# Refinement of layer 1: the order of two VectorE operations, mask and copy of the forward rows

**Profiler page.** One profiled execution on the slowest core, in us unless ns is written; L12 is line 12 of the kernel. 1 busy time (PEld: TensorE's weight loads), 2 busy tenths in 40 slices (PEclk: granted clock), 3 DMA queues, 4 the chain that ended last, 5 costly groups with the idle time before them and its releaser, 6 DMA issues. The chain is left out here.

```text
span 3524.0 us, 65875 instructions
## 1 busy us (share of the span) xinstructions
PE 3093.8 (88%) x24560; PEld 1946.3 (55%) x24560; DVE 2690.0 (76%) x4431; ACT 1639.6 (47%) x2872; POOL 2342.5 (66%) x1288
## 2 busy tenths in 40 slices
PE   3899999999999999999997765788628999999997
PEld 2455565555555655555554664666525555556552
DVE  1899989999999999999996773878446667665661
ACT  6445455454454554544431221778015544544551
POOL 1789989899899998998996000545024556655554
PEclk9999999999999999999999887999769999999998
DMA  6456455564554655544443799635833667767657
GB/s 144 96 133 149 117 147 128 125 154 123 130 147 119 154 130 134 141 113 113 121 116 81 280 218 221 165 112 142 147 101 100 153 163 184 178 165 184 170 134 192
DMA packets 626796, 513.03 MB, mean 146 GB/s; under 512 B 110848, under 2 KB 522304, under 8 KB 625728
## 3 DMA queue, kind: packets, MB, share of 16 engines
q1 hardware_dynamic: 578352, 472.47, 54.7%
q10 hardware_dynamic: 48144, 36.57, 3.5%
HBM read 258.27 MB, written 71.30 MB: 94 GB/s over the span
## 5 line engine op out<-in xcount | busy, mean ns | idle before, releaser
L272 POOL TENSOR_TENSOR c_pr<-c_pr 128x1024 f32<-128x1024 f32 x384 | 946.1, 2464 | 92.2 <-DVE c_pr L589 64.5
L489 PE MATMUL c_p<-c_y,w_hi 64*64 64x512 f32 x1024 | 528.4, 617 | 58.8 <-DVE c_pr L589 29.6
L589 DVE SCALAR_TENSOR_TENSOR c_pr<-c_p,b3p,c_x0o 128x512 f32<-128x512 f32 x640 | 474.3, 742 | 85.7 <-PE c_p L492 42.0
L492 PE MATMUL c_p<-c_ys,w_hi 64*64 64x512 f32 x1024 | 528.8, 618 | 0.0
L491 PE MATMUL c_p<-c_ys,w_hi 64*64 64x512 f32 x1024 | 528.8, 618 | 0.0
L490 PE MATMUL c_p<-c_y,w_hi 64*64 64x512 f32 x1024 | 528.7, 618 | 0.0
L598 DVE SCALAR_TENSOR_TENSOR c_py<-c_x0o,c_w,c_py 128x512 f32<-128x512 f32 x640 | 475.6, 743 | 13.7 <-ACT c_py L402 12.9
L1792 PE MATMUL s_pc<-s_gw,s_b 128*128 128x512 f32 x960 | 435.7, 605 | 12.4 <-DMA s_gw<-s_g 10.1
L1290 POOL TENSOR_TENSOR r_out<-r_x,r_out 128x1024 f32<-128x1024 f32 x64 | 154.1, 2407 | 412.5 <-DVE r_out L1359 412.4
L464 PE MATMUL c_pf<-c_th,wf_hi 128*128 128x512 f32 x768 | 356.8, 465 | 6.5 <-DVE c_out L609 5.6
L464 PE MATMUL c_p<-c_xh,w_hi 128*128 128x512 f32 x768 | 335.8, 437 | 10.5 <-POOL c_xl L298 8.8
(11 more groups left out here) (225 smaller groups left out, 7172.5 us busy)
## 6 DMA issues: line engine op xcount, KB each, us to landing
s_gw<-s_g SPq DMA_DIRECT2D x160, 272.0 KB, 5.4
c_x<-in_x_rows_dram SPq DMA_DIRECT2D x256, 160.0 KB, 3.4
c_x0o<-c_x0e SPq DMA_DIRECT2D x256, 130.0 KB, 3.6
c_xc<-in_x_dram SPq DMA_DIRECT2D x128, 256.0 KB, 4.5
c_ys<-c_y SPq DMA_DIRECT2D x256, 128.0 KB, 3.0
c_to<-c_te SPq DMA_DIRECT2D x256, 128.0 KB, 2.5
c_xr<-in_x_dram SPq DMA_DIRECT2D x256, 128.0 KB, 2.8
x<-c_out SPq DMA_DIRECT2D x256, 128.0 KB, 2.4
```

Source lines behind the costliest of these rows:

```text
L272: pool.tensor_tensor(PR[:, 2 * k:2 * k + 2, :], PR[:, 2 * k - 2:2 * k, :], PR[:, 2 * k:2 * k + 2, :], ALU.add).then_inc(add_done, 1)
L489: pe.matmul(a[LO, :], w3[LO, k, LO], Y[LO, m.s, :], **both)
L492: pe.matmul(b[LO, :], w3[UP, k + 1, UP], YS[UP, m.s, :], **both).then_inc(w3_done, 2)
L589: dve.scalar_tensor_tensor(rows(PR[:, k, :] if k < 8 else PL[:, m.s, :]), rows(p3[(9 * m.n + k) % 4][:, :]), t.b3p[:, bass.ds(m.b, 1), k], ...
```

**Starting point.**

| | us |
|---|---|
| median of 3 runs | 3522.3 (3518.74 to 3523.03) |
| the profiled execution's own time | 3525.79 |
| its span | 3524.0 |
| busy: TensorE / VectorE / ScalarE / GpSimd | 3093.8 / 2690.0 / 1639.6 / 2342.5 |
| first mask of the refinement to its last | 2193.8 to 2493.0 |
| busy from 2236 to 2464 us: GpSimd subtraction | 120.6 |
| same: VectorE mask / product by place | 60.7 / 59.8 |
| same: VectorE ZL / copies to T | 33.8 / 33.4 |
| same: ScalarE normalisation / absolute value / ZH | 102.9 / 50.4 / 29.0 |

**Reference program.**

```python
def _L1_conv_ref(x, weights1, refine_weights1):        # x is the normalised input
    x_ht = dht_2d(x)
    out_ht = spectral_pass(x_ht, weights1, size1, size2)          # 32 x 32 modes
    x_reconstructed = idht_2d(out_ht)
    mask = (jnp.abs(x - x_reconstructed) > ERR_TH).astype(x.dtype)
    x_refine = x * mask
    x_refine_ht = dht_2d(x_refine)
    out_ht = out_ht + spectral_pass(x_refine_ht, refine_weights1, size1, size2)
    return idht_2d(out_ht)
...
x = x + _L1_conv_ref(_gn(x), L1_conv_weights1, L1_conv_refine_weights1)
```

**Patch.** In the step of VectorE the block that masks a tile is placed ahead of the block that copies a tile of forward rows to T. The lags stay (mask 3 tiles behind, copy 4), and so do all operations, waits and semaphores.

```diff
                         scales(b + 1, 1 - s)
+                    if at := tile_at(b, s, here, before, q, MASK):
+                        b1, s1, n = at
+                        dve.wait_ge(abs_done, NT * b1 + (n + 1))
+                        dve.scalar_tensor_tensor(pairs(s1, n), halves(pR[n % 2][:, :]), ERR_TH, pairs(s1, n),
+                                                 ALU.is_gt, ALU.mult).then_inc(masked, 1)
                     if at := tile_at(b, s, here, before, q, TO_T):
                         b1, s1, n = at
                         dve.wait_ge(rows_done, NT * b1 + (n + 1))
                         dve.tensor_copy(T[s1].rearrange("p k (h c) -> p k h c", h=2)[:, :, :, CT * n:CT * n + CT],
                                         pT[:, :].rearrange("p (h c k) -> p k h c", h=2, c=CT)).then_inc(t_out, 1)
-                    if at := tile_at(b, s, here, before, q, MASK):
-                        b1, s1, n = at
-                        dve.wait_ge(abs_done, NT * b1 + (n + 1))
-                        dve.scalar_tensor_tensor(pairs(s1, n), halves(pR[n % 2][:, :]), ERR_TH, pairs(s1, n),
-                                                 ALU.is_gt, ALU.mult).then_inc(masked, 1)
```

**After the run.** Change in run time: -0.41%.

The changed kernel took 3509.29 us (median of 14 runs, 3494.20 to 3517.61), the kernel before 3523.82 us beside it (14 runs, 3517.44 to 3530.34). The ratio is 0.9959, with a 95% interval of 0.9948 to 0.9969, so it is faster by 0.41%, 14.5 us.

The account below looks back on a forecast made before the run. No engine was taken as full: a loop through VectorE and TensorE, 4.11 us a tile, bounds layer 1's refinement, a second loop close behind. Gains of 6.4, 2.8 and 0.5 us sum to 9.7, taken as 9: 3513 us, range 3506 to 3520.

Parts of the forecast that it names:

- The copy leaves the loop and hides behind TensorE's reconstruction: Refinement of layer 1: mask and reconstruction start 0.6 us earlier per tile; the copy runs while TensorE computes about 1 us.
- A second loop over GpSimd and ScalarE, 7.98 us for two tiles, takes most of the 0.6 us back: Refinement: product, subtraction, ScalarE's steps, ZL, product two tiles on; limits a tile to about 4.0 us, from 4.11.
- 0.1 us for each of 64 tiles, 6.4 us: Refinement of layer 1: each tile goes from 4.11 to about 4.0 us, taken as 6.4 us over all tiles.
- In the second half of a sample TensorE's own work, 4.03 us a tile, is the bound: Second half of each sample in the refinement: TensorE also has forward columns, so its work of about 4.03 us bounds a tile.
- Refilling after the sample boundaries, 7 x 0.4 = 2.8 us: After each sample boundary the loops refill, and the copy's 0.6 us is gained in full or nearly: 2.8 us.
- 0.5 us in the drain: End of the refinement: two masks no longer hold up TensorE, 2 to 3 us, but weight loads leave 0.5 us.
- Layers 2 and 3 just start earlier: After the refinement: layers 2 and 3 begin sooner, with no gain of their own counted.

**Why the prediction was right, and where its terms were off.**

The main cause: VectorE's copy of forward rows stood between the product and the mask, in a loop that VectorE and TensorE walk once per tile: product by the place factor, copy, mask, TensorE's next reconstruction, next product. It was the longest loop, 4.10 us a tile in the kernel before. With the mask first, the copy runs beside TensorE's reconstruction, and two undisturbed tiles take 7.85 us in place of 8.20. The runs show it in two ways. With the mask ahead only inside the samples the kernel took 3508.22 us against 3519.81, ratio 0.9964, while ahead only in each sample's first step it took 3518.66 us, ratio 0.9993. And with GpSimd's subtraction halved, so that the loop behind it is out of the way, a tile took 4.10 us with the copy ahead and 3.50 us with the mask ahead: 0.60 us less, which is the time from the copy's start to the mask's in the kernel before.

The prediction said 3513 us, 9 us faster, within 3506 to 3520. Measured: 3509.29 us. Point by point:

- *The copy leaves the loop and hides behind TensorE's reconstruction.* Right. From 2236 to 2464 us the product's wait for the reconstruction fell from 11.7 to 0.7 us.
- *A second loop over GpSimd and ScalarE, 7.98 us for two tiles, takes most of the 0.6 us back.* Right: two tiles now take 7.85 us, 3.50 and 4.35, with 8.20 us before. That this loop is what withholds the rest was tested: with its subtraction 1.10 us shorter, the changed order reaches 3.50 us in each tile, and in the old order a tile stays at 4.10 us.
- *0.1 us for each of 64 tiles, 6.4 us.* The sum is near (5.9 us in the mean of two profiles of each kernel), its parts are not. The 39 gaps from one product to the next that are neither behind tiles 4 and 5 of a sample nor at its end gave 8.7 us, 0.22 us each. There are five such gaps to a sample. Undisturbed they took 4.10, 4.10, 4.10, 4.20 and 4.32 us before the change and 3.51, 4.41, 3.50, 4.35 and 3.60 us after it, 0.29 us less each: the two-tile loop alternates short and long, and five gaps hold three short ones, where the estimate took every tile as half of a pair. Pauses of TensorE in some samples (next point) leave 0.22 us of the 0.29.
- *In the second half of a sample TensorE's own work, 4.03 us a tile, is the bound, so a little is gained there as well.* This step failed, because it left out that TensorE can pause. Where it doesn't, the second of the two gaps per sample behind tiles 4 and 5 did shorten, from between 4.08 and 4.31 us to between 3.90 and 3.99 (third to seventh sample). But the 16 gaps together went from 74.0 to 76.7 us in the mean, 2.7 us longer: the eight first ones together grew by 3.9 us and the second ones fell by 1.2. In the first ones TensorE stops for no cause that the profile shows, after 2 of the 32 forward-column matmuls of a step (rows of the changed kernel; 1.67 is the time in which TensorE waits for nothing that the profile shows, its "issue" gap):

```profile
2236.90 0.25 PE L741 MATMUL r_ph<-r_cols,r_t 128*64 128x32 f32 x2
...
2238.82 1.12 PE L741 MATMUL r_ph<-r_cols,r_t 128*64 128x32 f32 x30 [1.67 <-issue]
2239.87 1.81 PE L1072 MATMUL r_pz<-r_w 128*32 128x128 f32 x32
...
2242.36 0.69 DVE L1354 TENSOR_TENSOR r_zl<-r_pz,r_zh 128x512 fp32r<-128x512 f32 x1 [3.02 <-ACT r_zh L1264]
...
2243.30 1.23 DVE L1359 TENSOR_TENSOR r_out<-r_pr,r_place 128x1024 f32<-128x1024 f32 x1 [0.25 <-PE r_pr L1082]
```

  The product at 2243.30 comes 6.91 us after the one before it, and the pause of 1.67 us is only a part of that. Behind it the granted TensorE clock was 0.59 from 2240 to 2241 us and 0.50, the 1.2 GHz level, from 2241 to 2243, and 32 matmuls of the inverse columns took 1.81 us where they take 1.14 at a granted clock of 1.00. In the other profile of the changed kernel the same pause was 1.23 us, the clock stayed at 1.00, and the gap took 5.55 us. From the first product to the last such "issue" gaps at TensorE's matmuls add up to 16.0 and 13.5 us in two profiles of the kernel before, to 20.4 and 20.2 in two of the changed one, and to 25.0 us with the halved subtraction and the mask ahead. The kernels with the faster loop have more of them. What fills them was not tested. The DMA engines were busy for 0.89 of the pause of 1.67 us and for 0.13 of the 2 us behind it, but with the halved subtraction and the mask ahead two pauses of 0.5 us stand where the DMA share is 0.00, so that alone isn't the cause.
- *Refilling after the sample boundaries, 7 x 0.4 = 2.8 us.* Mechanism right, size too small: 3.7 us over the boundaries. An undisturbed one went from 5.56 to 4.72 us: 0.60 us is the copy, as said, and 0.24 us came on top, since VectorE's copy of the finished modes, which waits for TensorE, began 1.74 us after the product in place of 1.98. By itself this was worth little: with the mask ahead in the first step alone, the boundaries gained 3.8 us, of which 1.3 us was left at the end of the stage.
- *0.5 us in the drain, since loads fill the DMA engines.* It was about 1 us: from the last product to the first load of layers 2 and 3 the means are 79.4 us before and 78.3 after.
- *Layers 2 and 3 just start earlier.* The profiles agree: 954.1 us before and 954.3 us after, as means of two. They vary between 949.6 and 959.8 us from one execution to the next, whatever the order.

The stage's own gain, 10.7 us in two profiles of each kernel, lies just under the whole-kernel interval of 10.9 to 18.3 us (3523.82 x 0.0031 to 0.0052) and within that of the same two kernels measured once more, 10.2 to 19.0 us. Whether the rest up to 14.5 us is chance in so few profiles stays open.

No engine was near full before the change: from 2236 to 2464 us VectorE was busy 181.9 of the 228 us and TensorE's matmuls 183.2. The Trainium skill, "Perfetto Trace Analysis", section "Identifying the Most-Contended Engine", says to work first on the engine with the highest occupancy, where for TensorE it looks at the weight loads (150.1 us here) and not at the matmuls; its section "Optimization Strategy" then says to find the gaps and the semaphore that blocks them. This case is won by the second step alone: no work was taken from any engine, and VectorE's busy share even rose.

**What to carry to other kernels.**

When no engine is full, write down the loop that the waits form, with start times, and ask of each instruction on it whether the next one needs it; one that is merely in the way can be moved into the time in which another engine works. Then write down the second-longest loop before counting the gain: here 0.60 us was freed per tile and 0.15 to 0.22 us arrived. A loop that spans two tiles gives short and long tiles by turns, so count which of them a stretch holds.

**What the runs showed of the hardware that was not expected.**

- TensorE's "issue" gaps are not a fixed cost of the program. With the same 24560 matmuls they grew from 16.0 and 13.5 us to 20.4 and 20.2 between the first and the last product of the refinement when only VectorE's order was changed, and to 25.0 us when the loop was shortened again.
- A pause can cost more than its length. In the changed kernel TensorE paused for 4.48 us before 2275.09 us, and the granted clock was 0.50, the 1.2 GHz level, in the 4 us behind it; in the kernel before it paused for 3.85 us before 2292.07 us, with 0.50 in the 4 us behind it as well. A pause of 1.23 us, in the other profile of the changed kernel, was followed by a clock of 1.00.
- Records of back-to-back instructions overlap by some 0.04 to 0.11 us on VectorE and ScalarE: a mask of 1.21 us is followed by the copy 1.13 us after its start. With four instructions to a tile on VectorE, a bound from summed durations (1.21 + 1.21 + 0.68 + 0.68 = 3.78 us) is 0.28 us above the real one of 3.50.
- The spread between executions is large beside the effect: the changed kernel ran between 3494.20 and 3517.61 us, and layers 2 and 3, which the change doesn't touch, between 949.6 and 959.8 us.
